# Selective scan: eight of sixteen C products as a ScalarE copy and a TensorE product with diagonal tables

### What is the reference?

```python
# per direction k of 4, L = 1024 steps, 1536 channels, N = 16 states
dts = einsum('bkrl,kdr->bkdl', x_dbl[:, :, :R], dt_projs_weight)
Bs, Cs = x_dbl[:, :, R:R + N], x_dbl[:, :, R + N:]
delta = softplus(dts + dt_projs_bias[None, :, :, None])
def step(h, inp):
    ut, dt, bt, ct = inp
    dA = exp(dt[..., None] * A)
    h = dA * h + (dt * ut)[..., None] * bt[:, :, None, :]
    y = sum(h * ct[:, :, None, :], axis=-1)
    return h, y
out_y = scan(step) + Ds * xs       # the four directions are turned back and added
```

### What does the change do?

States 6, 7, 9 to 14 (`BY_TABLE`): ScalarE copies `states` into the slot, and TensorE multiplies the slot by a 128 x 1024 float32 table of eight diagonal blocks that hold C, in place of the transposition with the identity. The tables (16 of 512 KB) are zeroed in device memory during the layer's input stage, get their diagonals during the first tile, and are streamed through two buffers: two loads per tile when GpSimd has done state 12, six after its last state, each when the product two before it is done. The matmul that fills `ysum` with ones runs in bf16. The step projections are issued one unit sooner, and some units of the softplus pieces move.

```diff
+BY_TABLE = (6, 7, 9, 10, 11, 12, 13, 14)
...
-    STEPS_AT = (3, 7, 11, 15)
+    STEPS_AT = (2, 6, 10, 14)
...
-    PLUS_AT = (12, 20, 26, 34)
+    PLUS_AT = (12, 20, 26, 32)
...
-    DELTA_AT = (26, 34, 42, 50)
+    DELTA_AT = (26, 35, 43, 51)
...
-    SKIP_AT = 50
-    PRODUCTS_AT = {51: (0, 1), 52: (2, 3), 53: (4, 5), 54: (6, 7), 55: (8, 9), 56: (10,), 57: (11,), 58: (12,), 59: (13,),
-                   61: (14,)}
+    SKIP_AT = 51
+    PRODUCTS_AT = {51: (0, 1), 52: (2, 3), 53: (4, 5), 54: (6,), 55: (7, 8), 56: (9,), 57: (10,), 58: (11,), 59: (12,),
+                   60: (13,), 61: (14,)}
...
-    A_AT = 54
+    A_AT = 55
...
-        pick = a.sb("pick", [P, P])
-        ones = a.sb("ones", [P, HF])
+        pick = a.sb("pick", [P, P], BF16)
+        ones = a.sb("ones", [P, HF], BF16)
+        table = a.sb("table", [P, 2, L])
...
+            def fill_diagonal(b, i):
+
+                whole = tables[b * len(BY_TABLE) + i].rearrange("p c -> (p c)")
+                row = xdbl_dram[RK + NS + BY_TABLE[i], b, :]
+                sp.dma_start(bass.AP(whole.tensor, whole.offset, [[L + 1, P], [P, BLOCKS]]),
+                             bass.AP(row.tensor, row.offset, [[1, P], [P, BLOCKS]]),
+                             allow_slow_non_contiguous=True).then_inc(diagonals, 16)
+
+            def load_table(r):
+                b = place(r // len(BY_TABLE))[0]
+                sp.dma_start(table[:, r % 2], tables[b * len(BY_TABLE) + r % len(BY_TABLE)]) \
+                    .then_inc(table_loaded[r % 2], 16)
...
+                    if t == 0 and 4 <= n < 4 + len(BY_TABLE):
+                        for b in range(NB):
+                            fill_diagonal(b, n - 4)
+                    if n == 12:
+                        if t == 0:
+                            sp.wait_ge(diagonals, 16 * NB * len(BY_TABLE))
+                        for i in range(2):
+                            if t or i:
+                                sp.wait_ge(p_done, t * NS + (BY_TABLE[i - 2] - NS + 1 + ADDED + 1))
+                            load_table(t * len(BY_TABLE) + i)
...
+                for i in range(2, len(BY_TABLE)):
+                    sp.wait_ge(p_done, t * NS + (BY_TABLE[i - 2] + 1 + ADDED + 1))
+                    load_table(t * len(BY_TABLE) + i)
...
+            def multiply(n, t):
+                i = BY_TABLE.index(n)
+                pe.wait_ge(table_loaded[i % 2], t * (8 * len(BY_TABLE)) + 16 * (i // 2 + 1))
+                for m in range(BLOCKS):
+                    mm = pe.matmul(ysum[:, m * P:(m + 1) * P], prod[:, n % PR, m * P:(m + 1) * P],
+                                   table[:, i % 2, m * P:(m + 1) * P], start=False, stop=False, skip_group_check=True)
+                mm.then_inc(p_done, 1)
...
                         for m in PRODUCTS_AT.get(i, ()):
-                            add_product(m, False)
+                            if m in BY_TABLE:
+                                multiply(m, t)
+                            else:
+                                add_product(m, False)
...
+                        if k == 1 and n - 1 in BY_TABLE:
+
+                            act.wait_ge(h_used, t * U + (NK * n + USED))
+                            act.wait_ge(p_done, t * NS + (slot_freed(n - 1) + 2 + ADDED))
+                            act.activation(prod[:, (n - 1) % PR], states[:], ACT.Identity).then_inc(c_done, 1)
...
-                            if k == 1:
+                            if k == 1 and n - 1 not in BY_TABLE:
```

More of the change, by code:

```diff
@@ L160, in _, with scan_inputs @@
             mm.then_inc(spread, 1)
-def scan_inputs(nc, sems, xn, w_in, w_xproj, taps, xc_dram, z_dram, xdbl_dram):
+def scan_inputs(nc, sems, xn, w_in, w_xproj, taps, xc_dram, z_dram, xdbl_dram, tables):
+    BLANK = 512
     with ExitStack() as ctx:
@@ L176, in scan_inputs @@
         zero = a.sb("zero", [P, HF], BF16)
+        blank = a.sb("blank", [P, BLANK])
         ps = [a.ps(f"ps{i}", [P, L]) for i in range(2)]
@@ L181, in scan_inputs @@
         x_stored = [sems(f"pin_x_stored{i}") for i in range(NB)]
-        projected, evacuated, tapped, conv_done, xc_ready, tile_done, zeroed, xd_ready, xd_stored = (
-            sems(f"pin_{n}") for n in ("projected", "evacuated", "tapped", "conv_done", "xc_ready",
-                                       "tile_done", "zeroed", "xd_ready", "xd_stored"))
+        projected, evacuated, tapped, conv_done, xc_ready, tile_done, zeroed, xd_ready, xd_stored, blanked, wiped = (
+            sems(f"pin_{n}") for n in ("projected", "evacuated", "tapped", "conv_done", "xc_ready", "tile_done", "zeroed",
+                                       "xd_ready", "xd_stored", "blanked", "wiped"))
         block = ctx.enter_context(nc.Block())
@@ L208, in _ @@
             load(1, 1)
+            sp.wait_ge(blanked, 1)
+            for i in range(tables.shape[0]):
+                sp.dma_start(tables[i].rearrange("p (r c) -> p r c", c=BLANK),
+                             blank[:].unsqueeze(1).to_broadcast([P, L // BLANK, BLANK])).then_inc(wiped, 16)
             with sp.Fori(0, JT // 2 - 1) as pair:
@@ L223, in _ @@
             sp.wait_ge(xd_stored, 16)
+            sp.wait_ge(wiped, 16 * tables.shape[0])
         @block.tensor
@@ L294, in _ @@
             v.memset(zero[:], 0.0).then_inc(zeroed, 1)
+            v.memset(blank[:], 0.0).then_inc(blanked, 1)
             v.memset(pad[:].rearrange("p b h w -> p (b h w)"), 0.0).then_inc(conv_done, NB)
@@ L314, in _, with scan @@
                                                        tapped if t < 8 else conv_done, 1)
-def scan(nc, sems, ident_in, w_dt, params, xc_dram, xdbl_dram, y_dram):
+def scan(nc, sems, ident_in, w_dt, params, xc_dram, xdbl_dram, tables, y_dram):
     U = NK * NS
@@ L351, in scan, with slot_freed @@
     ADDED = NS
+    def slot_freed(n):
+        return n - PR if n >= PR else n - (NS - PR) if n < NS - PR else n - NS
     def turned(ap):
@@ L392, in scan @@
         b_loaded = [sems(f"scan_b_loaded{i}") for i in range(2)]
+        table_loaded = [sems(f"scan_table_loaded{i}") for i in range(2)]
         (wiped, cleared, const_loaded, steps_loaded, c_loaded, c_turned, c_ready, dts_ready, raw, decayed, plus_one, logged,
          summed, delta_ready, dtu_ready, exp_ready, g_ready, scanned, turned_back, h_used, c_done, p_done, d_ready, skipped,
-         a_made, y_evac, y_stored) = (
+         a_made, y_evac, y_stored, diagonals) = (
              sems(f"scan_{n}") for n in ("wiped", "cleared", "const_loaded", "steps_loaded", "c_loaded", "c_turned", "c_ready",
@@ L398, in scan @@
                                          "dtu_ready", "exp_ready", "g_ready", "scanned", "turned_back", "h_used",
-                                         "c_done", "p_done", "d_ready", "skipped", "a_made", "y_evac", "y_stored"))
+                                         "c_done", "p_done", "d_ready", "skipped", "a_made", "y_evac", "y_stored",
+                                         "diagonals"))
         block = ctx.enter_context(nc.Block())
@@ L718, in times_c @@
                                 c.unsqueeze(2).to_broadcast([P, BLOCKS, P]), ALU.mult).then_inc(c_done, 1)
-            def slot_freed(n):
-                return n - PR if n >= PR else n - (NS - PR) if n < NS - PR else n - NS
             v.memset(wdt[:].rearrange("p k d -> p (k d)"), 0.0).then_inc(wiped, 1)
@@ L1903, in build @@
     y_dram = dram("y_dram", [NB * JT + 1, P, L])
+    tables = dram("tables", [NB * len(BY_TABLE), P, L])
     H1, H3 = 12, 8
@@ L1921, in build @@
         group_norm(nc, sems, "gn0", xn, xn, gn_in, gn_out, load=x)
-        scan_inputs(nc, sems, xn, w_in, w_xproj, taps, xc_dram, z_dram, xdbl_dram.rearrange("r b l -> r (b l)"))
-    scan(nc, sems, ident, w_dt, params, xc_dram, xdbl_dram, y_dram)
+        scan_inputs(nc, sems, xn, w_in, w_xproj, taps, xc_dram, z_dram, xdbl_dram.rearrange("r b l -> r (b l)"), tables)
+    scan(nc, sems, ident, w_dt, params, xc_dram, xdbl_dram, tables, y_dram)
     with nc.sbuf_tensor("xr", [P, CT, NB, L], F32) as xr, nc.sbuf_tensor("coef", [P, H1 * NB], F32) as coef, \
```

### What did one profiled run look like?

One profiled execution on the slowest core, in us unless ns is written; L12 is line 12 of the kernel. 1 busy time (PEld: TensorE's weight loads), 2 busy tenths in 40 slices (PEclk: granted clock), 3 DMA queues, 4 the chain that ended last, 5 costly groups with the idle time before them and its releaser, 6 DMA issues. The chain is left out here.

```text
span 7974.6 us, 82976 instructions
## 1 busy us (share of the span) xinstructions
PE 6539.4 (82%) x27725; PEld 3974.6 (50%) x27762; DVE 5707.2 (72%) x4670; ACT 4472.4 (56%) x4663; POOL 4241.2 (53%) x1818
## 2 busy tenths in 40 slices
PE   8997777777777777777777777989778889799998
PEld 3434565555555555555655554434344434345554
DVE  5545999999999999999999996421399479303551
ACT  1116777777777777777777773201388345103550
POOL 0005999999989999998999993100000058100000
PEclk9998998889999898998989898999899989899999
DMA  2121111111111111111111113101311100122112
GB/s 85 61 74 42 56 59 56 58 59 59 57 56 59 56 57 60 60 56 56 61 53 61 58 56 135 63 21 42 42 32 30 44 4 0 41 71 67 46 41 75
DMA packets 192738, 432.98 MB, mean 54 GB/s; under 512 B 70635, under 2 KB 75243, under 8 KB 192188
## 3 DMA queue, kind: packets, MB, share of 16 engines
q1 hardware_dynamic: 192396, 428.64, 16.6%
HBM read 341.15 MB, written 87.43 MB: 54 GB/s over the span
## 5 line engine op out<-in xcount | busy, mean ns | idle before, releaser
L700 POOL TENSOR_TENSOR scan_g<-scan_b_row,scan_dtu 128x1024 f32<-128x1024 f32 x1536 | 3590.8, 2379 | 338.6 <-PE scan_states L475 325.3
L711 DVE TENSOR_TENSOR_SCAN scan_dA<-scan_dA,scan_g 128x1024 f32<-128x1024 f32 x768 | 1758.3, 2289 | 206.4 <-ACT scan_dA L636 203.6
L636 ACT ACTIVATE scan_dA<-scan_delta,scan_a_par 128x1024 f32<-128x1024 f32 x1536 | 1702.8, 1117 | 310.4 <-DVE scan_g L711 286.3
L711 DVE TENSOR_TENSOR_SCAN scan_g<-scan_dA,scan_g 128x1024 f32<-128x1024 f32 x768 | 1743.4, 2270 | 96.7 <-ACT scan_dA L636 96.7
L475 PE MATMUL scan_states<-scan_ident,scan_g 128*128 128x128 f32 x6144 | 974.2, 310 | 816.9 <-DVE scan_prod L717 805.8
L475 PEld LDWEIGHTS scan_states<-scan_ident,scan_g 128*128 128x128 f32 x6144 | 823.6, 162 | 1084.3 <-issue 1057.6
L475 PE MATMUL scan_states<-scan_ident,scan_back 128*128 128x128 f32 x6144 | 947.8, 305 | 168.4 <-ACT scan_back L597 164.8
L597 ACT ACTIVATE scan_back<-scan_dA 128x1024 f32<-128x1024 f32 x769 | 786.4, 1023 | 517.3 <-DVE scan_dA L711 514.7
L475 PEld LDWEIGHTS scan_states<-scan_ident,scan_back 128*128 128x128 f32 x6144 | 810.8, 158 | 407.4 <-ACT scan_back L597 298.8
L690 POOL TENSOR_TENSOR scan_dtu<-scan_delta,scan_xc 128x1024 f32<-128x1024 f32 x96 | 252.5, 2630 | 675.3 <-ACT scan_delta L594 670.6
L1500 DVE TENSOR_REDUCE att_top<-att_ps_s 128x1 f32<-128x1024 f32 x320 | 390.7, 1221 | 245.7 <-PE att_ps_s L1401 212.0
(11 more groups left out here) (196 smaller groups left out, 8469.3 us busy)
## 6 DMA issues: line engine op xcount, KB each, us to landing
scan_b_row<-xdbl_dram SPq DMA_DIRECT2D x384, 512.0 KB, 3.6
scan_xc<-xc_dram SPq DMA_DIRECT2D x25, 512.0 KB, 3.2
y_dram<-scan_yt SPq DMA_DIRECT2D x25, 512.0 KB, 5.5
z_dram<-pin_zt SPq DMA_DIRECT2D x24, 512.0 KB, 2.7
xc_dram<-pin_xc SPq DMA_DIRECT2D x24, 512.0 KB, 4.0
out_y<-y_dram SPq DMA_DIRECT2D x4, 3072.0 KB, 11.1
out_z<-z_dram SPq DMA_DIRECT2D x4, 3072.0 KB, 12.4
proj_o<-o SPq DMA_DIRECT2D x8, 1536.0 KB, 6.6
```

Source lines behind the costliest of these rows:

```text
L636: act.activation(dA[i % 2][:], delta[:, s, k], ACT.Exp, scale=a_par[:, s, k * NS + n:k * NS + n + 1]).then_inc(exp_ready, 1)
L700: pool.tensor_tensor(turned(unit) if k % 2 else plain(unit), plain(b_row[:, n % 2]), plain(dtu[:, k]), ALU.mult).then_inc(g_ready, 1)
L711: v.tensor_tensor_scan(x if k % 2 else y, x, y, 0.0, ALU.mult, ALU.add).then_inc(scanned, 1)
```

### How fast was the old version?

| | before |
|---|---|
| median of three runs | 7978.14 us |
| profiled execution | 7976.43 us, span 7974.6 us |
| TensorE (PE) busy | 6539.4 us (82%) |
| VectorE (DVE) busy | 5707.2 us (72%) |
| ScalarE (ACT) busy | 4472.4 us (56%) |
| GpSimd (POOL) busy | 4241.2 us (53%) |
| DMA | 54 GB/s over the span |
| granted TensorE clock, mean | 0.925 |

### What was expected?

VectorE bounds the scan almost without a gap, with TensorE setting the pace at units 51 to 61. Costs of 7 us against 4.5 gained give 2.5 us a tile, 60 in all plus a few for diagonals: 8040 us, 7930 to 8120.

### What happened to the run time?

The kernel now needs 2.0% more time.

The changed kernel takes 8138.36 us (median of four runs, 8115.04 to 8158.52) against 7976.55 us (7973.76 to 7988.01): ratio 1.0199, 95% interval 1.017 to 1.0228. That is 162 us more, 6.7 us for each of the 24 tiles.

What follows compares the result with a forecast made beforehand.

Steps and rivals of the forecast that it cites:

- this late request: Third table, asked for only after GpSimd's last product of the tile: forecast to add 1 to 2 us a tile.
- 7 us of cost against 4.5 us of gain: Per tile: TensorE's costs from unit 51 on against VectorE's gains; forecast net 2.5 us slower, 60 us in all.
- The five early copies: ScalarE copies replacing VectorE's early products: gaps of 0.3 to 1 us forecast, leaving a gain of 4 us a tile, not 6.
- The longer table product: TensorE, stretch after unit 61's product: four table products of 2.3 us and five groups, 14.6 us against 10.15, 4.5 more.
- the 10.15 us of before: Measured length, before the change, of the stretch following the product at 2067.43; the forecast's base for its 14.6 us.
- The earlier step projections and the ones in bf16: Steps issued earlier and the bf16 matmul: forecast to gain perhaps 0.5 us a tile.
- The skip term: Moved to unit 51, where TensorE already sets the pace: forecast to add about 1 us a tile.
- VectorE's 232 us: Eight VectorE instructions removed per tile, 9.7 us a tile: 232 us over 24 tiles if nothing came back.

### Why was the prediction right in direction and wrong in size?

**The main cause.** (A unit is one of the 64 recurrences of a tile on VectorE; a product is named by its state, 0 to 15.) The changed kernel is 162 us slower because SyncE asks for the third and fourth table of each tile too late. The request stands in SyncE's order behind a wait for GpSimd's last product of the tile, although the buffer is free some 3.5 us sooner. TensorE waits for the third table before product 9 (5.14 us in the tile read closely; all its waits on tables are 106.6 us in the whole trace), the next state's transpositions stand behind that product, ScalarE's copy behind them, the exponential behind the copy, and VectorE loses 8.2 us at unit 61. With only these two requests moved ahead of that wait, the loss there was 1.5 us and the same computation took 7976.87 us, level with the kernel before (ratio 1.0001, interval 0.9991 to 1.001).

**The step that failed.** I saw this late request and sized it at 1 to 2 us a tile. It measured 6.7: the tile became 6.65 us shorter when the requests moved, the rise of units 60 to 63 falling from 9.01 to 2.16 us. This term alone made the kernel slower; without it the kernel is level with before. Three things were missing from its sizing.
- TensorE came to the product sooner than I had laid out. I took 2.3 us for a table product and 1.09 for a group of transpositions; at the full clock they measured 1.79 and 0.87 from start to start, so there was less work to hide the load. The 1.09 came from a stretch of before in which the granted clock was 0.87 on the mean (2055 to 2068 us).
- The load did not come alone. Windows of TensorE in the changed kernel (us, busy, granted clock, DMA share, GB/s):

```profile
2102.00:2108.60 6.60, 6.60 (x60) 1.00 0.07 11
2108.60:2113.75 5.15, 0.02 (x1) 0.76 0.85 276
2113.75:2117.40 3.65, 3.65 (x17) 0.50 0.06 26
2117.40:2120.50 3.10, 3.10 (x27) 0.88 0.54 169
```

  276 GB/s for 5.15 us are 1.42 MB, nearly three transfers of 512 KB: the B row, the third and the fourth table, asked for together. The third was usable 6.1 us after its request (2107.61 to 2113.75). In the kernel with the requests moved the same table, asked for alone, landed in 3.3 us; no run moved the request and left its company as it was. For one such transfer the Trainium skill, in "DMA: Bandwidth & Descriptors", section "Anatomy of one DMA — SWDGE (gpsimd) path", gives a fit of 2.0 us plus the bytes at 436 GB/s, by which I estimate 3.2 us; it is fitted to GpSimd's path, but the fastest table landing in the traces, 3.2 us, agrees. The fit does not speak of what is asked for beside it.
- TensorE's clock fell in the wait. The windows show it granted in full before the wait and at half, 1.2 of 2.4 GHz, in the 3.65 us after it, where product 9 took 3.58 us instead of 1.79. The Trainium skill, in "TensorE: Matmul & The Clock Gate", section "HAM oscillation — how this bites in real kernels", tells of waits on DMA after which the matmuls start at the lower clock; the trace agrees (0.50).

**The other terms.** The prediction set 7 us of cost against 4.5 us of gain a tile. Without the late table its sum was +1.0 us, and the kernel with the two requests moved measured +0.07; that these lie so close is luck, since the terms behind them were off on both sides.
- The five early copies (VectorE's product gone, a ScalarE copy in its place) were to gain 4 us. Right: units 29, 33, 41, 45 and 49 became 4.5 us shorter, and the units behind them gave 0.6 back.
- The longer table product was the strongest cost in the sum, 4.5 us in one stretch. Too high: with two tables kept and never reloaded the kernel took 7971.09 us, and with the eight products summed by the plain transposition besides, which leaves C out, 7912.22 us: 59 us, 2.5 us a tile. Besides the lengths, the base was off: the 10.15 us of before that I added to were VectorE's pace, and TensorE was busy for 8.1 of 10 us there (2068 to 2078 us).
- The earlier step projections and the ones in bf16 were to give 0.5 us. Units 0 to 23 gained 2.4 us, of which 2.1 at units 6, 10, 14 and 18, where ScalarE takes the projections: its waits for them fell from 18.9 to 0.8 us between 2000 and 3000 us. That points to the earlier steps; no run moved them alone, and what the bf16 ones gave is not shown.
- Units 56 to 59 became 2.0 us shorter, where the sum had only cost: at unit 57 VectorE had waited 1.85 us for TensorE and then run a product of 1.22 us; now it waits 1.15 us for the exponential behind the copy.
- One wait was not seen. The last 'plus one' of the softplus, moved from unit 34 to unit 32, needs a buffer that TensorE frees only with a sum it ends 3.85 us later; put back alone, the kernel took 8109.54 us, 29 us less by the medians and 10 us by the steady tiles of the traces.
- The skip term, moved to unit 51, was priced at 1 us; VectorE lost 2.0 in units 52 to 55. The copy at unit 53 needs the slot of product 0, which TensorE sums only after the skip term. In 14 of the 24 tiles that term took 1.88 us, as in every tile of before, and unit 53 took 4.66 us against 3.33 before: 1.3 us, near the price. In the other ten it took 3.1 to 3.3 us, at a granted clock of 0.55 to 0.58 (1.00 in the six of the 14 that I looked at), and unit 53 took 6.35: 3.0 us more than before. So the rest of the loss goes with the lower clock; no run moved the skip term back alone.

**Where VectorE's 232 us went,** with the tables in time. The kernel with the two requests moved is no faster than before: in us a tile, -2.3 (units 0 to 23), -1.0 and -1.6 (24 to 31 and 36 to 51) and -2.0 (56 to 59) are eaten by +2.5 at the 'plus one' (32 to 35), +2.3 at the slot of product 0 (52 to 55) and +2.2 at the end, where table products are twice as long (with plain transpositions the end measured -0.4). The sum is +0.07.

### What carries over to other kernels?

A request for a load belongs where its buffer comes free, not behind a wait that has nothing to do with it: SyncE issues in order, and a wait ahead of a prefetch is part of its latency (here 161 of 8138 us hung on one such wait). When work goes to another engine in a loop where all wait for each other, price the place in that engine's order as well as the length: the copy, the 'plus one' and the table product were each short, and each held up what stood behind it.

### What did the runs show of the hardware?

- A float32 product of 128 x 128 blocks leaves two records per matmul and a transposition one: 16 in 1.79 us against 8 in 0.87 us, start to start at the full clock. The ratio of two was expected; the lengths were a fifth to a quarter below the estimates, which came from a stretch with the lower clock in it (0.87 granted from 2055 to 2068 us of before) and from a mean over 1000 us.
- Streaming 192 tables of 512 KB costs almost nothing when they are asked for in time: 7976.87 us with the streaming and 7971.09 us without it.
- A load of 512 KB asked for together with two others was usable 6.1 us after its request, and asked for alone 3.3 us after it.
- The same skip term of four records took 1.88 us in 14 tiles of the changed kernel (granted clock 1.00 in the six looked at) and 3.1 to 3.3 us in ten (0.55 to 0.58); in the kernel before it took 1.88 us in all 24.
